# The remaining features' first-half product, formed once in pass 2 and added for chunk 1 by VectorE

## The chip, the cores and the metric

The kernel runs on one core of a Trainium2 chip. The metric is the device time of one execution in microseconds (us). Four engines work side by side: PE (TensorE, the matmuls), DVE (VectorE), ACT (ScalarE) and POOL (GpSimd), and SP starts most of the DMA transfers. Each engine runs its own instructions in order and waits on semaphores for the others.

## What is computed

The input x is 32 batches of 64 x 1024 float32, and four layers follow one another, each added to x. The change touches the second one, a gated MLP with an adapter (LoRA) chosen per batch:

```
gate = x @ W_gate.T + 0.5 * (x @ A_gate[l].T) @ B_gate[l].T      # F = 2752 features
up   = x @ W_up.T   + 0.5 * (x @ A_up[l].T)   @ B_up[l].T
act  = silu(gate) * up
x    = x + act @ W_down.T + 0.5 * (act @ A_down[l].T) @ B_down[l].T
```

The layers before and after it are a per-batch 64 x 64 product, a long convolution (S4D) and another per-batch 64 x 64 product with a bias.

## The kernel before

**Tiling.** The 32 batches are worked in two passes of 16 (`p` = 0, 1). A pass has two chunks of 512 columns (8 batches of 64 rows each; `c` = 0, 1). The 1024 elements over which a product sums are 8 blocks of 128, called halves `kh` = 0 and 1 of `KH` = 4 blocks. Of the 2752 features 21 groups of 128 are worked in `frame`, with a Strassen-like scheme of seven products `Q1` ... `Q7` on 2 x 2 blocks (halves by chunks); the remaining 64 features (`REST`) for gate and up together make one 128-column weight tile and are worked ahead of the frames.

**Float32 in parts.** Each operand is split into a high and a low float32r part: ACT copies the high part, DVE subtracts to get the low one. `split3` then needs three matmuls for each block of 128: high x high, high x low, low x high.

**Which x operands exist.** `form` makes seven operands of x per pass in `xop`. `Q1` is the first half of chunk 0, `Q2` its second half, `Q3` the second half of chunk 1, and `Q5` is the first half of chunk 1 minus the first half of chunk 0. The first half of chunk 1 itself is not held. `x_parts(c, kh)` says which operands add up to a half: chunk 0 needs `Q1` and `Q2`, chunk 1 needs `Q1` and `Q5` for the first half and `Q3` for the second. So `rest_main(p, 0)` has 24 matmuls of 512 columns and `rest_main(p, 1)` has 36.

**The start of a pass on each engine.** PE (function `pass_`): `rest_main(p, 0)`, the adapter units `unit(p, 0)` and `unit(p, 1)` (24 matmuls of 256 columns each, chunk 0), `unit(p, 2)` (36, chunk 1), `rest_lora(p, 0)` (8 matmuls), `unit(p, 3)` (36), `rest_main(p, 1)`, `rest_lora(p, 1)`, then `frame(p, 0)`. In pass 2 the sum of the remaining features' chunk 0 is in PSUM bank 1 and that of chunk 1 in bank 5; `unit(1, 0)` uses bank 0. All four units share one split buffer (`UNIT_HL`), so ACT can form unit u + 1 (`unit_hi`) only when PE has used unit u (`w_used`), and DVE follows with `unit_lo`. The raw weights of unit u + 2 are loaded by SP (four transfers of 128 KB, `load_unit`) when DVE has finished with unit u.

DVE (function `pass_`): in pass 2 it ends the pass before with two evacuations (`finish`, L1937), then `unit_lo` of units 0, 1 and 2, `t_unit` 0 and 1 (the adapters' results scaled and split, L1741 to L1751), `lr_lo_part` (L1730, wanted by `rest_lora`), `unit_lo` 3, `rest_out(p, 0)`, `t_unit` 2 and 3, `sums` and `a_low` for frame 0, `rest_out(p, 1)`, `ad_low`, `a_low`, and `frame`.

**The end of the remaining features.** When `rest_lora(p, c)` is done (`rest_done`), ACT takes silu of the gate rows (`rest_silu`, L897), and DVE multiplies with the up rows (`rest_out`, L1777) and splits the result into `act_rest` (L1779, L1781). `a_down(p, -1)` on PE uses it in frame 0 after `Q5`, and waits besides for `ad_low` (L1848).

**What SP does then.** `load_ad(p, 0)` waits for that `ad_low` (`ad_lo`), and behind it in SP's queue stand the four loads of frame 1's weights (`loads_of(p, 1)`, L464). In frame 0 DVE forms the `sums` of frame 1 (L1831 to L1838) when these have landed, and behind the sums, in order, the addition into `t5` that frees bank 2 (L1871, `ev`). PE's product `Q3` of frame 0 waits for that addition.

**Scratch tiles.** `u2`, `t5`, `u3`, `g0`, `g1` are [128, 512] float32. Between the passes `t5`, `u3`, `g0` and `g1` lie under one of the three operand buffers of the down projection, whose last reader is the down projection's last step on PE.

Of the kernel before, what the change touches and what calls it, by code (L numbers as in the profile page):

```python
# [6 lines left out]
ALU = mybir.AluOpType  # L7
ACT = mybir.ActivationFunctionType
# [4 lines left out]
P = 128  # L13
# [13 lines left out]
REST = F - NF * P  # L27
# [11 lines left out]
Q1, Q6, Q5, Q7, Q2, Q3, Q4 = range(NPROD)  # L39
# [59 lines left out]
def build(nc, x, lora, keys, length, w0, wgu, wrest, wd, wds, agu, ad, bgu, bd, log_dt, c_ri, log_ar, a_im,  # L99
          d_skip, w3, out):  # L100
    ctx = ExitStack()
    with ctx:
        def sem(name):
            return ctx.enter_context(nc.semaphore(name))
# [153 lines left out]
        rest_done = sem("rest_done")  # L258
        rest_mul = sem("rest_mul")
        rest_step = sem("rest_step")  # L260
        t_step = sem("t_step")
        t_ready = sem("t_ready")
        raw_in = [sem(f"raw_in{i}") for i in range(4)]
# [120 lines left out]
        def n_silu(p, f):  # L384
            return p * (2 * NF + 2) + 2 + 2 * f
# [466 lines left out]
        def _(act):  # L852
# [21 lines left out]
            def unit_hi(p, u, kh):  # L874
                buf = UNIT_RAW[u]
                act.wait_ge(w_in[buf], 16 * (RAW_PASS[buf] * p + {"rest": 1, 0: 4, 1: 5, 2: 8, 3: 9}[u]))
                if u == "rest":
                    if p:
                        act.wait_ge(*step_done(0, ND - 3))
                elif u == 0:  # L880
                    if p:
                        act.wait_ge(*step_done(0, ND - 2))
                else:
                    act.wait_ge(w_used, p * USED_PASS + 2 * u - 1 + kh)
                if u == "rest":
                    r, h, _ = rest_views(kh)
                    copy(h, r).then_inc(w_hi, 1)
                    return
                (r0, h0, _), (r1, h1, _) = unit_views(u, kh)
                copy(h0, r0)  # L890
                copy(h1, r1).then_inc(w_hi, 1)

            def rest_silu(p, c):
                act.wait_ge(rest_done, 2 * p + c + 1)
                if c == 1:
                    act.wait_ge(rest_mul, 2 * p + 1)
                act.activation(g0[0:REST, :], ps[0:REST, REST_BANK[p][c], :], ACT.Silu).then_inc(silu_done, 1)  # L897

            def lr_split(p):
                act.wait_ge(lr_in, 64 * (p + 1))  # L900
# [151 lines left out]
            def pass_(p):  # L1052
                first = p == 0
                if first:
                    l0_copy(0, 0)
                    unit_hi(0, "rest", 0)
                    l0_copy(0, 1)
                    unit_hi(0, "rest", 1)
                    l0_copy(0, 2)
                    unit_hi(0, 0, 0)  # L1060
                    l0_copy(0, 3)
                    form_hi(0, 0)
                    l0_copy(0, 4)
                    form_hi(0, 1)
                    l0_copy(0, 5)
                    unit_hi(0, 0, 1)
                    l0_copy(0, 6)
                    l0_copy(0, 7)
                else:
                    for u in ("rest", 0):  # L1070
                        for kh in range(2):
                            unit_hi(p, u, kh)
                if first:
                    form_hi(0, 2)
                for kh in range(2):
                    unit_hi(p, 1, kh)
                if first:
                    form_hi(0, 3)
                for kh in range(2):
                    unit_hi(p, 2, kh)  # L1080
                lr_split(p)
                for kh in range(2):
                    unit_hi(p, 3, kh)
                rest_silu(p, 0)
                if first:
                    form_hi(0, 4)
                act.wait_ge(w_used, p * USED_PASS + 8)
                a_split(p, 0, Q1)
                a_split(p, 0, Q6)
                act.wait_ge(w_used, p * USED_PASS + 9)  # L1090
                a_split(p, 0, Q5)
                a_split(p, 0, Q7)
                if first:
                    form_hi(0, 5)
                rest_silu(p, 1)
                xraw_free(act, p)
                ad_split(p, -1, None)
                a_split(p, 0, Q2)
                a_split(p, 0, Q3)
                if first:  # L1100
                    form_hi(0, 6)
                frame(p, 0, (1, 0), False)
                frame(p, 1, (1, 1), False)
                with act.Fori(0, NGRP - 1) as g:
                    frame(p, GRP * g + 2, (g + 1, 2), False)
                    frame(p, GRP * g + 3, (g + 2, 0), False)
                    frame(p, GRP * g + 4, (g + 2, 1), False)
                frame(p, NF - 1, (NGRP, 2), True)
                if first:

                    act.wait_ge(ws_stored, 16 * LEFT)
                    for q in range(NQ):
                        l0_copy(1, q)
                    down(0, {2: [lambda: form_hi(1, 0)], 5: [lambda: form_hi(1, 1)], 9: [lambda: form_hi(1, 2)],
                             11: [lambda: save_p1(0)], 14: [lambda: form_hi(1, 3)], 18: [lambda: form_hi(1, 4)],
                             24: [lambda: form_hi(1, 5)], 42: [form_last]})
                else:
                    down(1, {11: [lambda: save_p1(1)], 22: [sine_u], 23: [sine_u_quarter], 24: [sines_of_step],
                             26: [sine_v], 27: [exp_u], 29: [exp_v]})
# [42 lines left out]
        def _(pe):  # L1162
# [22 lines left out]
            def x_parts(c, kh):  # L1185

                return ((Q1,), (Q2,))[kh] if c == 0 else ((Q1, Q5), (Q3,))[kh]
# [20 lines left out]
                                        skip_group_check=True)  # L1208
                return ins

            def rest_main(p, c):
                buf = UNIT_HL["rest"]
                for kh in range(2):
                    pe.wait_ge(w_lo, p * W_PASS + UNIT_W["rest"] + kh + 1)
                    for i, m in enumerate(x_parts(c, kh)):
                        ins = split3(ps[:, REST_BANK[p][c], :], lambda k: whl[:, buf, 0, kh * KH + k, :],
                                     lambda k: whl[:, buf, 1, kh * KH + k, :],
                                     lambda k: xop[:, m, 0, k, :], lambda k: xop[:, m, 1, k, :], KH,
                                     kh == 0 and i == 0)
                if c == 1:  # L1220
                    ins.then_inc(w_used, 1)

            def rest_lora(p, c):
                bank = ps[:, REST_BANK[p][c], :]
# [150 lines left out]
            def pass_(p):  # L1375
                if p:

                    pe.wait_ge(x_lo, NPROD + 2)
                    pe.wait_ge(d_ev, n_evd(0, 8, 1))
                else:  # L1380
                    pe.wait_ge(x_lo, 2)
                    pe.wait_ge(l0_copied, 6)
                rest_main(p, 0)
                unit(p, 0)
                unit(p, 1)
                pe.wait_ge(x_lo, p * NPROD + 4)
                if p:
                    pe.wait_ge(d_ev, n_evd(0, 9, 0))
                unit(p, 2)
                rest_lora(p, 0)  # L1390
                unit(p, 3)
                if p:
                    pe.wait_ge(d_ev, n_evd(0, 9, 1))
                else:
                    pe.wait_ge(l0_copied, NQ)
                rest_main(p, 1)
                rest_lora(p, 1)
                frame(p, 0)
                with pe.Fori(1, NF) as f:
                    frame(p, f)  # L1400
                if p == 0:
                    pe.wait_ge(w0_ready, NQ + 1)
                    l0(1, 0)
                    pe.wait_ge(ev, n_ev(0, NF - 1) + 5)
                    l0(1, 1)
                    l0(1, 2)
                    a_down(0, NF - 1)
                    for q in range(3, 6):
                        l0(1, q)
                    pe.wait_ge(ev, n_ev(0, NF))  # L1410
                    l0(1, 6)
                    pe.wait_ge(t_ready, 10)
                    l0(1, 7)
                down(p)
# [59 lines left out]
        def _(dve):  # L1474
# [298 lines left out]

            def rest_out(p, c):

                dve.wait_ge(silu_done, n_silu(p, 0) - 1 + c)
                tt(u3[0:REST, :], g0[0:REST, :], ps[REST:P, REST_BANK[p][c], :], ALU.mult).then_inc(rest_mul, 1)  # L1777
                dve.wait_ge(rest_mul, 2 * p + c + 1)
                dve.tensor_copy(act_rest[0:REST, c, :], u3[0:REST, :]).then_inc(rest_step, 1)  # L1779
                dve.wait_ge(rest_step, 4 * p + 2 * c + 1)  # L1780
                tt(act_rest[REST:P, c, :], u3[0:REST, :], f32(act_rest[0:REST, c, :]),  # L1781
                   ALU.subtract).then_inc(rest_step, 1)
# [421 lines left out]
```

## Time and profile before

| | |
|---|---|
| time, median of 3 runs | 1714.29 us (1710.01 to 1715.8) |
| the profiled execution's own time | 1718.79 us, of which the span 1717.1 us |
| PE busy | 1656.9 us (96%), 8664 matmuls |
| DVE busy | 1266.4 us (74%) |
| ACT busy | 709.3 us (41%) |
| POOL busy | 460.5 us (27%) |
| mean granted TensorE clock | 0.986 of full speed |

The profile's tables are read so: a timeline row gives start, duration, engine, line, operation, tiles (written <- read), shape and count; neighbouring instructions of one line are merged into a row, and what stands in brackets is how long the engine sat idle before it and what released it. A matmul's row lasts some 0.15 us longer than its successor's start, since matmuls are pipelined and their ends are modelled: the steps between starts are what counts. All times are from the start of the span. The second pass begins at 792.6 us.

### The profile page before, as it was taken

To read this page: it belongs to the slowest core of one execution; us is meant where nothing else is said; L and a number is where in the kernel's file an instruction comes from. 1 tells how busy PE (TensorE), PEld (TensorE's weight loads), DVE (VectorE), ACT (ScalarE), POOL (GpSimd) and SP (SyncE) were. 2 spreads that over 40 slices of the span, in tenths; PEclk is the share of its full clock that TensorE was granted. 3 is DMA by queue.
4 is the path that set the end of the run, shared out by engine and by line. 5 is a ranking of instruction groups with operands and counts; after the bars stand their busy time and mean duration, and the time that the engine had idled before them with its cause. 6 is when DMAs were issued, how large, how long until landed. Compare 5 with 4: busy or idle time off the path is not lost.

```text
span 1717.1 us, 27107 instructions
## 1 busy us (share of the span) xinstructions
PE 1656.9 (96%) x8664; PEld 1420.6 (83%) x8664; DVE 1266.4 (74%) x1801; ACT 709.3 (41%) x1075; POOL 460.5 (27%) x525
## 2 busy tenths in 40 slices
PE   6899999999998998999999999999999999989998
PEld 6778888888887877888888888888887787879997
DVE  4877778777874875765777777777758987658887
ACT  4433333333332543433333333333334633346656
POOL 6135654444442010002121222222211100443330
PEclk9999999999999999999999999999999999999999
DMA  8545655554556687775333333333327877667744
GB/s 242 192 149 162 187 177 158 167 158 161 161 162 239 224 280 269 243 268 174 111 119 106 117 119 104 113 119 107 116 94 234 270 245 242 230 244 244 239 167 196
DMA packets 148090, 313.73 MB, mean 183 GB/s; under 512 B 18243, under 2 KB 42979, under 8 KB 146755
## 3 DMA queue, kind: packets, MB, share of 16 engines
q1 hardware_dynamic: 110578, 218.17, 39.2%
q0 software_dynamic: 20176, 63.43, 11.6%
q10 hardware_dynamic: 17280, 31.46, 4.9%
q8 instruction: 27, 0.44, 0.1%
q14 instruction: 29, 0.23, 0.0%
HBM read 249.78 MB, written 69.50 MB: 186 GB/s over the span
## 4 chain that ended last, share of the span: by engine, by line
PE 73%; DVE 11%; DMA 6%; issue 4%; POOL 2%; ACT 2%; SPq 1%; another core or an unknown queue 1%; ACTq 0%; DVEq 0%; POOLq 0%
PE ps L1168 55%; PE ps L1437 5%; PE ps L1206 4%; PE ps L1434 3%; DVE dhl L1915 3%; DMA ysub<-act_dram 2%; DMA draw<-in_bd,row_d 1%; PE ps L1466 1%; POOL wbd L658 1%; PE ps L1247 1%; PE ps L1245 1%; DVE draw L1927 1%; DVE xop L1819 1%; PE ps L1450 1%; ACT dhl L855 1%
## 5 line engine op out<-in xcount | busy, mean ns | idle before, releaser
L1168 PE MATMUL ps<-xop,aop_a 128*128 128x512 f32 x2016 | 474.4, 391 | 0.8 <-DVE aop_a L1842 0.8
L1168 PEld LDWEIGHTS ps<-xop,aop_a 128*128 128x128 f32 x2016 | 373.9, 188 | 75.3 <-issue 1.0
L1168 PE MATMUL ps<-dhl 128*128 128x512 f32 x1680 | 390.4, 393 | 8.5 <-DVE dhl L1915 8.4
L1168 PEld LDWEIGHTS ps<-dhl 128*128 128x128 f32 x1680 | 315.8, 189 | 80.2 <-DVE dhl L1915 14.9
L1168 PE MATMUL ps<-xop,aop_b 128*128 128x512 f32 x1512 | 368.7, 393 | 4.9 <-issue 3.1
L1168 PEld LDWEIGHTS ps<-xop,aop_b 128*128 128x128 f32 x1512 | 280.6, 190 | 60.4 <-issue 5.3
L855 ACT ACTIVATE dhl<-draw 128x1024 fp32r<-128x1024 f32 x156 | 164.6, 1059 | 264.8 <-PE ps L1168 155.1
L1915 DVE TENSOR_TENSOR dhl<-draw,dhl 128x1024 fp32r<-128x1024 f32 x156 | 189.8, 1221 | 78.2 <-ACT dhl L855 76.1
L658 POOL DMA_INDIRECT lb_raw<-in_bgu,row_b x168 | 176.9, 1053 | 76.5 <-issue 38.7
L672 POOL TENSOR_SCALAR row_b<-row_b 128x4 int32<-128x4 int32 x40 | 22.6, 566 | 529.4 <-DVE lb_hl L1859 529.4
L1842 DVE TENSOR_TENSOR aop_b<-raw,aop_b 128x512 fp32r<-128x512 f32 x84 | 61.4, 731 | 81.1 <-ACT aop_b L855 80.9
L855 ACT ACTIVATE aop_a<-asum 128x512 fp32r<-128x512 f32 x84 | 48.6, 625 | 171.0 <-DVE asum L1834 137.4
L1206 PEld LDWEIGHTS ps<-t_hl,lb_hl 128*128 128x128 f32 x672 | 97.6, 190 | 9.9
L1437 PE MATMUL ps<-ug,toep 128*128 128x192 f32 (+5 forms) x768 | 104.0, 286 | 0.0
L1437 PEld LDWEIGHTS ps<-ug,toep 128*128 128x128 f32 x768 | 103.7, 196 | 0.0
L1206 PE MATMUL ps<-t_hl,lb_hl 128*128 128x256 f32 x672 | 100.4, 282 | 0.0
L1884 DVE TENSOR_TENSOR g<-ps,u 128x512 f32<-128x512 f32 x42 | 29.0, 691 | 59.4 <-PE ps L1206 59.4
L1842 DVE TENSOR_TENSOR aop_a<-asum,aop_a 128x512 fp32r<-128x512 f32 x84 | 68.4, 852 | 2.7 <-ACT aop_a L855 2.7
L855 ACT ACTIVATE aop_a<-raw 128x512 fp32r<-128x512 f32 x84 | 52.6, 626 | 42.6 <-PE ps L1168 24.8
L843 POOL COPY ug<-x1s 128x256 f32 x64 | 42.1, 661 | 102.2 <-PE ps L1437 94.9
L968 ACT ACTIVATE g<-ps 128x512 f32<-128x512 f32 x42 | 25.1, 597 | 103.0 <-PE ps L1206 103.0
L1168 PE MATMUL ps<-xop,whl 128*128 128x256 f32 (+1 forms) x360 | 59.6, 326 | 7.6 <-DVE whl L1726 6.1
(240 smaller groups left out, 2307.9 us busy)
## 6 DMA issues: line engine op xcount, KB each, us to landing
raw<-in_wgu SPq DMA_DIRECT2D x168, 256.0 KB
draw<-act_dram SPq DMA_DIRECT2D x140, 256.0 KB
rtoep<-k_dram SPq DMA_DIRECT2D x64, 512.0 KB, 4.4
draw<-ws_dram SPq DMA_DIRECT2D x80, 256.0 KB
draw<-in_wd SPq DMA_DIRECT2D x76, 256.0 KB
ysub<-act_dram SPq DMA_DIRECT2D x60, 256.0 KB
wsum<-in_wds SPq DMA_DIRECT2D x20, 512.0 KB
act_dram<-t ACTq DMA_DIRECT2D x40, 256.0 KB, 2.1
```

Source lines behind the costliest of these rows:

```text
L658: pool.indirect_dma_start(out=dst, out_offset=None, in_=table, in_offset=bass.IndirectOffsetOnAxis(ap=index, axis=0)).then_inc(landed, 16)
L672: pool.tensor_scalar(mine, mine, 1.0, None, ALU.add).then_inc(row_next, 1)
L843: pool.tensor_copy(ug[:, j, :, :].rearrange("p l (c b) -> p l c b", c=NCH), x1h[:, :, :, :, g * URING + j]).then_inc(ug_ready, 1)
L855: return act.activation(dst, src, ACT.Copy)
L968: act.activation(g0[:, :], ps[:, BA, :], ACT.Silu).then_inc(silu_done, 1)
L1168: ins = pe.matmul(bank, wt, r, start=start and k == 0 and n == 0, stop=stop and k == nk - 1 and n == 2, skip_group_check=True)
L1206: ins = pe.matmul(bank[:, half * HT:half * HT + HT], tile[:, hl, 4 * c + 2 * half + g, :], t_hl[:, c, g, half, :], start=False, stop=stop ...
L1434: pe.matmul(y[:, d * B:], tile[:, j, block], u_hl[:, j, part, 0:n], start=d == 0 and m == 0, stop=False)
L1437: ins = pe.matmul(y[:, d * B:], toep[:, j, block], u[:, 0:n], start=False, stop=d == KB - 1)
L1842: tt(aop(i, 1), a_source(i), f32(aop(i, 0)), ALU.subtract).then_inc(a_lo, 1)
L1884: tt(g1[:, :], ps[:, BC, :], u2[:, :], ALU.add).then_inc(ev, 1)
L1915: tt(hl[:, 1, :, :], draw[s % RAW_RING][:, :, :], f32(hl[:, 0, :, :]), ALU.subtract).then_inc(d_lo, 1)
```

## The change

In pass 2 only, the product of the remaining features' weights with the first half of chunk 0's x (operand `Q1`) is no longer formed a second time for chunk 1. `rest_main(1, 0)` is cut in its two halves. After the first one (12 matmuls into bank 1) PE goes on with `unit(1, 0)`; ACT copies the whole bank, [128, 512], into `t5`; PE then waits for the copy (`rest_saved`) and adds the second half. `rest_main(1, 1)` leaves out the 12 matmuls of `Q1` and keeps `Q5` and `Q3`. When chunk 1's sum is done, DVE adds the saved gate rows into `t5` and the saved up rows into `u3`, two additions of [64, 512]; ACT's silu waits for the first and reads `t5`, and DVE's product waits for both and reads `u3`.

```diff
@@ scalar, rest_silu @@
-                act.activation(g0[0:REST, :], ps[0:REST, REST_BANK[p][c], :], ACT.Silu).then_inc(silu_done, 1)
+                src = ps[0:REST, REST_BANK[p][c], :]
+                if p and c:
+                    act.wait_ge(rest_sum, 1)
+                    src = t5[0:REST, :]
+                act.activation(g0[0:REST, :], src, ACT.Silu).then_inc(silu_done, 1)
@@ scalar, pass_ (behind unit_hi of "rest" and of unit 0, in pass 2) @@
+                    act.wait_ge(rest_first, 1)
+                    copy(t5[:, :], ps[:, REST_BANK[1][0], :]).then_inc(rest_saved, 1)
@@ tensor, rest_main @@
-            def rest_main(p, c):
+            def rest_main(p, c, khs=(0, 1)):
-                for kh in range(2):
+                for kh in khs:
                     pe.wait_ge(w_lo, p * W_PASS + UNIT_W["rest"] + kh + 1)
-                    for i, m in enumerate(x_parts(c, kh)):
+                    parts = (Q5,) if (p, c, kh) == (1, 1, 0) else x_parts(c, kh)
+                    for i, m in enumerate(parts):
@@ tensor, pass_ @@
-                rest_main(p, 0)
-                unit(p, 0)
+                if p:
+                    rest_main(p, 0, (0,)).then_inc(rest_first, 1)
+                    unit(p, 0)
+                    pe.wait_ge(rest_saved, 1)
+                    rest_main(p, 0, (1,))
+                else:
+                    rest_main(p, 0)
+                    unit(p, 0)
@@ vector, rest_out @@
+                up = ps[REST:P, REST_BANK[p][c], :]
+                if p and c:
+                    dve.wait_ge(rest_done, 2 * p + c + 1)
+                    tt(t5[0:REST, :], ps[0:REST, REST_BANK[p][c], :], t5[0:REST, :], ALU.add).then_inc(rest_sum, 1)
+                    tt(u3[0:REST, :], up, t5[REST:P, :], ALU.add).then_inc(rest_sum, 1)
+                    dve.wait_ge(rest_sum, 2)
+                    up = u3[0:REST, :]
                 dve.wait_ge(silu_done, n_silu(p, 0) - 1 + c)
-                tt(u3[0:REST, :], g0[0:REST, :], ps[REST:P, REST_BANK[p][c], :], ALU.mult).then_inc(rest_mul, 1)
+                tt(u3[0:REST, :], g0[0:REST, :], up, ALU.mult).then_inc(rest_mul, 1)
```

## Rows read from the trace of the kernel before

**Rows 1.** The page, part 4: the chain that ended last, share of the span by engine.

```profile
PE 73%; DVE 11%; DMA 6%; issue 4%; POOL 2%; ACT 2%; SPq 1%; another core or an unknown queue 1%; ACTq 0%; DVEq 0%; POOLq 0%
```

**Rows 2.** PE's timeline, 782 to 845 us: start, us, engine, line, operation, count.

```profile
792.60 8.65 PE L1168 MATMUL ps<-xop,whl 128*128 128x512 f32 x48
801.49 3.13 PE L1168 MATMUL ps<-xop,whl 128*128 128x256 f32 x24 [0.23 <-DVE whl L1726]
807.89 6.05 PE L1168 MATMUL ps<-xop,whl 128*128 128x256 f32 x36 [3.27 <-DVE whl L1726]
813.78 1.12 PE L1206 MATMUL ps<-t_hl,lr_hl 128*128 128x256 f32 x8
814.74 12.67 PE L1168 MATMUL ps<-xop,whl 128*128 128x256 f32 x72
...
828.20 8.35 PE L1168 MATMUL ps<-xop,aop_a 128*128 128x512 f32 x36
836.38 0.64 PE L1242 MATMUL ps<-act_rest,ad_hl 128*128 128x256 f32 x4
...
842.80 2.46 PE L1168 MATMUL ps<-xop,aop_b 128*128 128x512 f32 x10
```

**Rows 3.** DVE's timeline of the same stretch.

```profile
795.04 2.36 DVE L1937 TENSOR_TENSOR x0r<-ps,x0r 128x1024 f32<-128x1024 f32 x2 [6.67 <-remote]
...
798.32 0.42 DVE L1726 TENSOR_TENSOR whl<-wraw,whl 128x256 fp32r<-128x256 f32 x1
...
808.00 0.42 DVE L1726 TENSOR_TENSOR whl<-wraw,whl 128x256 fp32r<-128x256 f32 x1
...
812.33 1.23 DVE L1730 TENSOR_TENSOR lr_hl<-lr_raw,lr_hl 128x1024 fp32r<-128x1024 f32 x1
...
824.09 0.69 DVE L1842 TENSOR_TENSOR aop_a<-raw,aop_a 128x512 fp32r<-128x512 f32 x1
...
829.43 0.69 DVE L1777 TENSOR_TENSOR u<-g,ps 64x512 f32<-64x512 f32 x1
...
831.33 0.43 DVE L1848 TENSOR_TENSOR ad_hl<-ad_raw,ad_hl 128x256 fp32r<-128x256 f32 x1
...
838.90 0.69 DVE L1831 TENSOR_TENSOR asum<-raw 128x512 f32<-128x512 f32 x1
...
841.51 0.68 DVE L1871 TENSOR_TENSOR t<-ps,u 128x512 f32<-128x512 f32 x1
```

**Rows 4.** ACT's timeline of the same stretch.

```profile
793.39 1.34 ACT L855 ACTIVATE whl<-wraw 128x256 fp32r<-128x256 f32 x4 [5.82 <-issue]
799.92 0.72 ACT L855 ACTIVATE whl<-wraw 128x256 fp32r<-128x256 f32 x2 [5.19 <-PE ps L1168]
...
828.50 0.57 ACT L897 ACTIVATE g<-ps 64x512 f32<-64x512 f32 x1
...
831.80 0.58 ACT L855 ACTIVATE u<-ps 128x512 f32<-128x512 f32 x1
```

**Rows 5.** The chain that ended last, 775 to 850 us: the transfer ahead of unit 2.

```profile
804.05 2.15 DMA wraw<-in_agu
```

**Rows 6.** SP's timeline, 775 to 850 us: issues of transfers.

```profile
831.78 0.33 SPq L461 DMA_DIRECT2D ad_raw<-ad_of_batches  x1
```

**Rows 7.** PE's timeline around four other waits, at 44, 76, 222 and 1430 us.

```profile
47.53 4.55 PE L1168 MATMUL ps<-xop,whl 128*128 128x256 f32 x36 [2.35 <-DVE whl L1726]
...
90.86 4.61 PE L1168 MATMUL ps<-xop,aop_b 128*128 128x512 f32 x12 [3.08 <-issue]
...
226.33 4.41 PE L1168 MATMUL ps<-xop,aop_b 128*128 128x512 f32 x12 [1.78 <-DVE t L1871]
...
1436.61 3.78 PE L1168 MATMUL ps<-dhl 128*128 128x512 f32 x8 [2.92 <-DVE dhl L1915]
```

**Rows 8.** Stretches of PE: us, busy (matmuls), granted clock, DMA share, GB/s.

```profile
804.60:807.90 3.30, 0.03 (x2) 1.00 0.48 122
807.90:811.30 3.40, 3.40 (x16) 0.50 0.33 90
```

More of the change, by code:

```diff
@@ L260, in build @@
         rest_step = sem("rest_step")
+        rest_first = sem("rest_first")
+        rest_saved = sem("rest_saved")
+        rest_sum = sem("rest_sum")
         t_step = sem("t_step")
@@ L1221, in rest_main @@
                     ins.then_inc(w_used, 1)
+                return ins
             def rest_lora(p, c):
```

## Prediction

> **What bounds the kernel now.** I read the chain that ended last first: 73% of it is PE [rows 1]. So matmuls that go are worth their time only if PE does not then wait for something else. The change lies between 792 and 845 us, so next come PE's timeline there (where does it stand still, and for whom), then DVE's and ACT's (how long before PE's need is each operand there), and last the transfers. The reader is to see four things.
>
> First, unit 0's last low part is done at 798.32 + 0.42 = 798.74 us, its first one 0.68 us sooner, at 798.06 [rows 3], because DVE came out of a wait of 6.67 us only at 795.04 and had the evacuations to do. PE's 24 matmuls of the remaining features fill that time almost exactly: 792.60 + 24 x 0.227 = 798.05. (0.227 us is the step of a 512-column matmul: 836.38 - 828.20 over 36; a 256-column one steps by 0.12, from the 72 merged matmuls of 814.74 less 36 x 0.227 [rows 2].)
>
> Second, between unit 1 and unit 2 PE stands 3.27 us [rows 2]: unit 2's weights, whose transfers SP starts when unit 0's low parts are done, land at 806.2 [rows 5], and ACT and DVE need some 1.6 us more. The granted clock is 1.00 in the wait and 0.50, the lower of its two levels, in the 3.4 us behind it [rows 8]: 36 matmuls of unit 2 take 5.9 us (starts 807.89 to 813.78) where unit 3's 36 take 4.3.
>
> Third, that lower clock costs nothing today: `rest_lora` needs `lr_lo`, done at 812.33 + 1.23 = 813.56 [rows 3], and starts at 813.78 [rows 2].
>
> Fourth, in frame 0 PE is close behind DVE: `Q3` starts at 842.80 [rows 2] and needs the addition that ends at 841.51 + 0.68 = 842.19 [rows 3]. Back from there it is one chain without air: the sums start at 838.90, when the last of frame 1's weights has landed; its loads stand in SP's queue behind the transfer issued at 831.78 [rows 6], which waited for `ad_low`, done at 831.33 + 0.43 = 831.76; and that waited for the remaining features' result, started at 829.43 [rows 3].
>
> **The change part by part.**
>
> *Removed: 12 matmuls of 512 columns in `rest_main(1, 1)`.* 12 x 0.227 = 2.7 us, all on PE's path. Behind them PE finds the first weights of frame 0 ready: low part done at 824.78 [rows 3], while PE would arrive at 828.20 - 2.7 = 825.5. So -2.7 us. The Trainium skill (TensorE: Matmul & The Clock Gate, "Back-to-back issue gap") gives about 131 ns as the sustained spacing at 512 columns; by it the saving would be 1.6 us. The trace's own matmuls of this shape step by 227 ns, and the trace decides.
>
> *Moved: the second half of `rest_main(1, 0)`, 12 matmuls, behind unit 0.* The first half now ends at 792.6 + 2.7 = 795.3 us, and unit 0 still can't start before 798.06: a new PE wait of 2.7 us. Unit 0 ends at 801.2 as before, the other half runs to 804.0 and covers unit 1's splitting (0.23 us of wait [rows 2] goes), unit 1 ends at 806.9 instead of 804.6. Unit 2 can't start before 807.9, since its transfer hangs on unit 0's low parts alone. So the 2.7 us come out of the 3.27 us wait: zero up to unit 2. Its second half needs unit 1 done at 806.9, then ACT (0.7) and DVE (0.8): 808.5 against 808.42 now [rows 3]. DVE's `t_unit` 0 and 1 and `lr_lo` stand behind that, and so does `rest_lora`: +0.1 us.
>
> *Added: ACT's copy [128, 512], 0.58 us by the same copy at 831.80.* ACT is free from 794.7 to 799.9 [rows 4]; the copy is ready at about 796.1, and PE wants it at 801.2. Queued behind it on ACT is unit 1's high part, which waits for PE until 799.9 anyway. Nothing, and if that cover were gone, 0.6 us.
>
> *Added: two DVE additions [64, 512] ahead of silu and product of chunk 1.* The nearest row is the product itself, same shape and one operand in PSUM: 0.69 us, 0.72 with its step to the next [rows 3]. Today silu (828.50, 0.57 us [rows 4]) is done while DVE still forms the operands ahead. Now DVE does both additions (1.44 us), and silu, released by the first, runs beside the second and ends just about with it. So the product starts 1.4 us later relative to PE, and with it `ad_low`, SP's loads, the sums and the addition for `Q3`, while ACT's copies for `ad_low` and what follows come some 1.7 us later and still ahead of DVE. `a_down` has 4.6 us of room (836.38 against 831.76) and keeps 3.2. `Q3` had 0.6: the addition at 842.19 + 1.4 = 843.6, PE's start at 843.7, against 842.80, all relative to the end of `rest_lora`. That is +0.9 us. Bounds: 0 if the loads land sooner than a rigid shift says, +1.5 if the silu with its hand-overs comes wholly behind the additions.
>
> *The clock.* The new wait of 2.7 us may bring the lower level as the old one did. Of five waits of PE between 1.78 and 3.27 us, four were followed by it: 12 matmuls of 512 columns took 4.61 and 4.41 us instead of 2.9, eight took 3.78, and unit 2's 36 took 6.05; after the wait of 2.35 us 36 matmuls took 4.55 as usual [rows 2, 7]. One such stretch costs 1.5 us of PE. Behind the new wait it would lie on unit 0, the moved half and unit 1, and now that is not hidden: unit 1's end sets unit 2's second half and so `lr_lo`. And with `lr_lo` at 815.1 and unit 2 at full clock from 808.5 to 812.8, a second wait of 2.3 us stands ahead of `rest_lora`, with the same danger. Without the first one that second wait is 1.4 us (812.3 to 813.7), shorter than any of the five. The old lower stretch goes, for no gain.
>
> **The sum,** against the profiled execution's 1718.79 us (span 1717.1 and 1.7 around it): -2.7 + 0.1 + 0.9 = -1.7 us, 1717.1 us. That execution lies 4.5 us above the median of the runs, 1714.29; against the median the forecast is 1712.6 us.
>
> **The rivals.**
>
> *R1, one lower stretch.* The new wait lowers the clock once: -1.7 + 1.5 = -0.2 us, 1714.1. For it the four of five; against it that the wait rests on DVE's idle 6.67 us, whose releaser the profile calls "remote": if DVE comes sooner in most executions, unit 0 is ready at 795.3 and there is no wait.
>
> *R2, two lower stretches, the other side.* The wait before `rest_lora`, grown to 2.3 us by the first, brings a second one on unit 3 and `rest_main(1, 1)`: +1.3 us, 1715.6. It decides from the point where unit 1 ends a microsecond late.
>
> *R3, no wait at `Q3`.* If the loads or DVE keep their time, only +0.1 is given back: -2.6 us, 1711.7. Against it the chain of rows 3, and the 1.78 us that PE waited for this very addition, L1871, in a frame of pass 1 [rows 7].
>
> *R4, the removed matmuls were hidden.* Only if frame 0's first weights were late; they are 0.7 us early. 1714.3.
>
> **How the numbers follow.** Forecast 0.37, R1 0.20, R2 0.28, R3 0.10, R4 and others 0.05. The cases reach from 1711.7 to 1715.6. The runs of the kernel before scatter from 4.3 us below to 1.5 above their median, and lower stretches may fall elsewhere in the remaining 900 us; with about 2 us for that on either side the range is 1709.5 to 1717.5. This kernel's measurement can tell some 0.3%, 5.1 us, from no change. No case reaches that by itself; only scatter does, sooner on the fast side, where the forecast and two of the rivals lie: faster 0.09, same 0.86, slower 0.05.
>
> **What the profile would show.** PE with 12 matmuls fewer (8652); a PE wait of about 2.7 us ahead of unit 0, one of under 1.2 us ahead of unit 2 instead of 3.27, one of 1.4 ahead of `rest_lora`, and one of 0.9 ahead of `Q3` in frame 0, released by L1871; ACT's copy near 796 with PE never waiting for it; silu and product of chunk 1 starting 1.4 us later against the end of `rest_lora`. The granted clock from 798 to 820 us tells forecast, R1 and R2 apart. The prediction is wrong if unit 2 starts well before or after 807.9, if the wait at `Q3` exceeds 2 us, or if the time moves by over 5 us: then the change acts somewhere I have not looked.

## The result

| | before | after |
|---|---|---|
| median of 17 runs each | 1714.29 us (1709.91 to 1716.87) | 1708.67 us (1701.38 to 1713.72) |
| ratio, with its 95% interval | | 0.9966 (0.9955 to 0.9978) |
| the profiled execution's own time and span | 1718.79, 1717.1 us | 1713.72, 1712.2 us |
| mean granted clock of it | 0.986 | 0.989 |

The kernel became faster by 5.6 us at the medians; the ratio of 0.9966 is 0.34%. The forecast was 1712.6 us, -1.7, and the range ended at 1709.5: the time fell 0.8 us below it. The direction was right, the size not.

The page of the changed kernel, parts 1 and 4 (busy time and share; the chain that ended last):

```profile
PE 1650.6 (96%) x8652; PEld 1415.3 (83%) x8652; DVE 1268.2 (74%) x1803; ACT 709.7 (41%) x1076; POOL 461.2 (27%) x525
...
PE 71%; DVE 13%; DMA 8%; issue 3%; ACT 2%; POOL 1%; SPq 1%; ACTq 0%; DVEq 0%; POOLq 0%
```

Twelve matmuls fewer than the 8664 of before, and PE still carries the chain [rows 1].

PE's timeline of the changed kernel at the start of pass 2, to be held against [rows 2]:

```profile
794.77 11.42 PE L1177 MATMUL ps<-xop,whl 128*128 128x512 f32 x72
807.06 4.54 PE L1177 MATMUL ps<-xop,whl 128*128 128x256 f32 x36 [0.88 <-DVE whl L1744]
812.99 1.22 PE L1215 MATMUL ps<-t_hl,lr_hl 128*128 128x256 f32 x8 [1.39 <-DVE lr_hl L1748]
814.05 9.95 PE L1177 MATMUL ps<-xop,whl 128*128 128x256 f32 x60
823.83 1.12 PE L1215 MATMUL ps<-t_hl,lr_hl 128*128 128x256 f32 x8
824.79 8.35 PE L1177 MATMUL ps<-xop,aop_a 128*128 128x512 f32 x36
...
840.34 3.02 PE L1177 MATMUL ps<-xop,aop_b 128*128 128x512 f32 x12 [0.80 <-DVE t L1897]
```

The first row is 24 matmuls of the remaining features and 48 of units 0 and 1, in one stretch. Then PE waits 0.88 us ahead of unit 2 (3.27 before), 1.39 ahead of `rest_lora` (none before) and 0.80 ahead of `Q3` in frame 0 (none before). From the pass's first matmul to frame 0's it took 824.79 - 794.77 = 30.0 us; in the profile of before 828.20 - 792.60 = 35.6 us [rows 2].

DVE of the changed kernel, against [rows 3], and ACT's two new places, against [rows 4]:

```profile
794.08 2.36 DVE L1963 TENSOR_TENSOR x0r<-ps,x0r 128x1024 f32<-128x1024 f32 x2 [3.54 <-PE ps L1366]
...
797.35 0.42 DVE L1744 TENSOR_TENSOR whl<-wraw,whl 128x256 fp32r<-128x256 f32 x1
...
825.91 0.68 DVE L1798 TENSOR_TENSOR t<-ps,t 64x512 f32<-64x512 f32 x1
826.62 0.69 DVE L1799 TENSOR_TENSOR u<-ps,t 64x512 f32<-64x512 f32 x1
827.43 0.68 DVE L1803 TENSOR_TENSOR u<-g,u 64x512 f32<-64x512 f32 x1
...
839.60 0.68 DVE L1897 TENSOR_TENSOR t<-ps,u 128x512 f32<-128x512 f32 x1
```

```profile
797.71 0.60 ACT L858 ACTIVATE t<-ps 128x512 f32<-128x512 f32 x1 [1.55 <-PE ps L1177]
...
826.70 0.63 ACT L904 ACTIVATE g<-t 64x512 f32<-64x512 f32 x1 [1.51 <-DVE t L1798]
```

DVE waited 3.54 us ahead of its evacuations, for PE's last step of the pass before, where the profile of before has 6.67 us for "remote". Unit 0's low parts were done 3.0 us after the pass's first matmul (797.77 - 794.77), not 6.1. ACT's copy stood ready at 798.3, 3.5 us into the pass and before PE asked for it. The two additions are at 825.91 and 826.62, silu beside the second, the product at 827.43.

### The profile page after: what moved, and what is told of

The parts are those of the page before. It is cut to its first block, busy times and chain, and to the rows that moved or that the text cites. A ratio compares the mean times of both kernels' runs of the same rounds, so it can differ in the third digit from the quotient of the medians.

```text
span 1712.2 us, 27088 instructions
## 1 busy us (share of the span) xinstructions
PE 1650.6 (96%) x8652; PEld 1415.3 (83%) x8652; DVE 1268.2 (74%) x1803; ACT 709.7 (41%) x1076; POOL 461.2 (27%) x525
## 4 chain that ended last, share of the span: by engine, by line
PE 71%; DVE 13%; DMA 8%; issue 3%; ACT 2%; POOL 1%; SPq 1%; ACTq 0%; DVEq 0%; POOLq 0%
PE ps L1177 52%; PE ps L1455 5%; PE ps L1215 4%; DVE dhl L1941 3%; DMA ysub<-act_dram 3%; PE ps L1452 3%; DMA raw<-in_wgu 2%; DMA draw<-in_bd,row_d 1%; PE ps L1484 1%; POOL wbd L661 1%; PE ps L1259 1%; PE ps L1257 1%; DVE xop L1845 1%; DVE draw L1953 1%; PE ps L1190 1%
## 5 line engine op out<-in xcount | busy, mean ns | idle before, releaser
L858 ACT ACTIVATE aop_b<-raw 128x512 fp32r<-128x512 f32 x84 | 52.7, 627 | 33.9 <-PE ps L1177 30.7
```

Of the source, the lines that this page charges most:

```text
L858: return act.activation(dst, src, ACT.Copy)
```

## The experiments

The ratios are to the runs of the kernel before on the same chip, with 95% intervals; the microseconds are the ratio's distance from 1 times that kernel's median (1714.0, 1711.8, 1711.5 and 1712.9 us for e1 to e4, e5 to e8, e9 to e12 and e13 to e15). A set has 11 or 12 runs, e1 only 6 and e14 9; the kernel before has 26 to 35 in each of the four groups.

| run | ratio | us | first matmul of pass 2 to frame 0, us |
|---|---|---|---|
| e1 removal only | 0.9969 (0.9957 to 0.9981) | -5.3 | 32.0, with a lower stretch |
| e2 moved only | 0.9995 (0.9986 to 1.0004) | -0.9 | 32.7 |
| e3 the change without the additions | 0.9965 (0.9953 to 0.9976) | -6.0 | 31.6, with a lower stretch |
| e4 the change again | 0.9974 (0.9963 to 0.9986) | -4.5 | 30.0 |
| e5 the kernel before, as a run | 0.9984 (0.9968 to 1.0000) | -2.7 | 33.2 |
| e6 twelve matmuls more | 1.0026 (1.0010 to 1.0041) | +4.5 | 35.9 |
| e7 six matmuls fewer | 0.9983 (0.9968 to 0.9998) | -2.9 | 31.8 |
| e8 removal in pass 1 | 0.9988 (0.9976 to 1.0001) | -2.1 | 33.2 |
| e9 change, SP's order | 0.9980 (0.9967 to 0.9992) | -3.4 | 31.5, with a lower stretch |
| e10 change, rest_main(1, 1) split | 0.9993 (0.9978 to 1.0007) | -1.2 | 30.6 |
| e11 both | 0.9995 (0.9982 to 1.0007) | -0.9 | 30.8 |
| e12 the change, third | 0.9971 (0.9956 to 0.9985) | -5.0 | 30.9 |
| e13 the kernel before, as a run | 0.9997 (0.9983 to 1.0010) | -0.5 | 33.2 |
| e14 removal only, again | 0.9965 (0.9950 to 0.9980) | -6.0 | 32.0, with a lower stretch |
| e15 twelve more, again | 1.0006 (0.9994 to 1.0018) | +1.0 | 35.9 |

**The kernel before once more (e5, e13).** No edit.

> The kernel before, unchanged, as a run of its own: it says how far two sets of runs of one program lie apart, and gives a second profile of it. All theories: ratio 1.000. Theory S (the 6.67 us wait of DVE and the 3.27 us wait ahead of unit 2 were a chance of one profiled execution): unit 2 starts some 12.3 us after the pass's first matmul, as in the four other kernels, not 15.3. A theory that the kernel before always has that stall, and any change of PE's stream loses it: 15.3 us again.

> The kernel before as a run of its own, a second time (the first gave 0.9984). Theory O, that a set measured as a run of its own lies some 1.5 to 2 us under the common runs of the kernel before, whatever it holds: 0.998 to 0.999 again, and the change's three measurements (0.9966, 0.9974, 0.9971) are then about -3 us against it, near the -2.1 of the rows. Theory D, that a matmul in this place is worth nearly twice its PE time: 1.000.

PE's timeline of e5, and the one row of DVE ahead of the pass:

```profile
789.88 8.50 PE L1168 MATMUL ps<-xop,whl 128*128 128x512 f32 x48
798.61 3.13 PE L1168 MATMUL ps<-xop,whl 128*128 128x256 f32 x24 [0.23 <-DVE whl L1726]
802.08 4.55 PE L1168 MATMUL ps<-xop,whl 128*128 128x256 f32 x36 [0.33 <-DVE whl L1726]
808.55 1.22 PE L1206 MATMUL ps<-t_hl,lr_hl 128*128 128x256 f32 x8 [1.92 <-DVE lr_hl L1730]
809.60 12.67 PE L1168 MATMUL ps<-xop,whl 128*128 128x256 f32 x72
...
823.06 8.35 PE L1168 MATMUL ps<-xop,aop_a 128*128 128x512 f32 x36
...
837.66 2.91 PE L1168 MATMUL ps<-xop,aop_b 128*128 128x512 f32 x12
```

```profile
789.19 2.35 DVE L1937 TENSOR_TENSOR x0r<-ps,x0r 128x1024 f32<-128x1024 f32 x2 [3.54 <-PE ps L1354]
```

The waits are 0.23 and 0.33 us ahead of units 1 and 2 and 1.92 us ahead of `rest_lora`; `Q3` (the last row) has none, and DVE waited 3.54 us. So the 6.67 us, the 3.27 us ahead of unit 2, and the lower clock behind it belonged to one profiled execution: the other sixteen profiles of this study, whatever the kernel, have 3.5 us there. What held DVE in that one execution isn't shown. The span from the pass's start to frame 0 is 823.06 - 789.88 = 33.2 us. That is the base the change has to be held against, and the 5.6 us by which this way is shorter in the second of the first two profiles are 2.4 us stall (35.6 - 33.2) and 3.2 us change. (That the medians also differ by 5.6 us is chance: they don't rest on these two executions.) As a measurement, the same program came out at 0.9984 and 0.9997 of itself.

**Removal only (e1, e14).** The kernel before without the 12 matmuls, and with nothing in their place, so its result lacks them:

```diff
-                    for i, m in enumerate(x_parts(c, kh)):
+                    for i, m in enumerate((Q5,) if (p, c, kh) == (1, 1, 0) else x_parts(c, kh)):
```

> The kernel before, with the 12 matmuls of Q1 left out of rest_main(1, 1) and nothing else changed (the saved half is not added, so chunk 1 of the remaining features in pass 2 lacks it). Theory S, my sum: 12 x 0.227 = -2.7 us, ratio 0.9984. Theory M, that the moved half is what gave the gain beyond the sum: the same -2.7 here. Theory P, that the gain beyond the sum comes with any change of PE's stream (its place in time or in memory) and not from the order: -5 us or more already here, ratio 0.997.

> The kernel before without the 12 matmuls of Q1, again (chunk 1 of the remaining features in pass 2 lacks that half); its first measurement, 0.9969, had only six runs. By the rows -2.7 us against the copy of the kernel before of this call; theory O: 0.9970 here with 0.9985 for the copy; theory D: 5 us under the copy.

PE's timeline of e1, and the granted clock (0.50, the number behind the count in brackets) behind its wait:

```profile
792.66 8.50 PE L1168 MATMUL ps<-xop,whl 128*128 128x512 f32 x48
...
811.34 1.95 PE L1206 MATMUL ps<-t_hl,lr_hl 128*128 128x256 f32 x8 [1.94 <-DVE lr_hl L1730]
813.08 10.75 PE L1168 MATMUL ps<-xop,whl 128*128 128x256 f32 x60
...
824.62 8.35 PE L1168 MATMUL ps<-xop,aop_a 128*128 128x512 f32 x36
```

```profile
811.50:814.90 3.40, 3.40 (x17) 0.50 0.26 75
```

Behind 813.08 PE has 60 matmuls, 12 fewer than e5 behind 809.60. The span of 32.0 us contains a stretch at a granted clock of 0.50, 1.2 GHz, right behind the 1.94 us wait: the eight matmuls of `rest_lora` took 1.95 us instead of 1.22, and the 60 behind them 10.75 instead of the 9.95 of the changed kernel, 1.5 us together. Without that it is 30.5, which is 33.2 - 2.7: the rows give the removal its PE time. The measured -5.3 and -6.0 are twice that.

**Moved only (e2).** The changed kernel with `parts = x_parts(c, kh)` in `rest_main` and without the edits in `rest_silu` and `rest_out`.

> The changed kernel with its order (first half, unit 0, wait for ACT's copy, second half) but with all 36 matmuls in rest_main(1, 1) and without DVE's two additions; it computes the same as the kernel before. Theory S: 0 to +0.1 us, ratio 1.000, with the risk of +1.5 to +3 where the clock falls behind a wait ahead of unit 0. Theory M: -3 to -4 us, ratio 0.998, with the wait ahead of unit 2 shorter than 3.27 us and unit 2 starting sooner after the pass's start than the 15.3 us of before. Theory P: about -3 us too, by another way: no difference of order in the trace, only a shorter span elsewhere.

```profile
791.97 11.41 PE L1174 MATMUL ps<-xop,whl 128*128 128x512 f32 x72
804.11 4.55 PE L1174 MATMUL ps<-xop,whl 128*128 128x256 f32 x36 [0.73 <-DVE whl L1741]
810.19 1.22 PE L1212 MATMUL ps<-t_hl,lr_hl 128*128 128x256 f32 x8 [1.53 <-DVE lr_hl L1745]
...
824.71 1.55 PE L1174 MATMUL ps<-xop,aop_a 128*128 128x512 f32 x6
```

824.71 - 791.97 = 32.7 us, 0.45 us less than e5, and all of it is there by `rest_lora`: it starts 18.2 us into the pass instead of 18.7. The second half of the remaining features covers the splitting of unit 1's weights (there is no row between 791.97 and 804.11: the wait of 0.23 us is gone), so unit 1 ends sooner; unit 2's second half, DVE's work behind it, and `lr_lo`, follow. Measured it is -0.9 us, with an interval of -2.4 to +0.7: most of the 5.6 us doesn't come from the moved half.

**The change without the additions (e3), and the change again (e4, e12).** e3 is the changed kernel with silu and product reading PSUM as before, so its result lacks the saved half; e4 and e12 have no edit.

> The changed kernel without DVE's two additions: silu and product read PSUM as before (the saved half is copied and not added). Theory S: -2.6 us, ratio 0.9985, and no wait ahead of Q3 in frame 0 of pass 2. Theory M: -6 us, ratio 0.9965. If the additions cost the 0.9 us of my sum, this one is 0.9 us faster than the changed kernel.

> The changed kernel once more, on the same chip as the three partial ones, to compare with them. Theory S: -1.7 us, ratio 0.999; its first measurement: 0.9966 [0.9955, 0.9978], -5.6 us at the medians. If the first measurement holds, 0.9965 again; if it was a matter of chip or moment, nearer to 0.999. In its trace the wait of DVE ahead of the evacuations at the start of pass 2 is either short (3.5 us, as in the first profile of the changed kernel) or long (6.7 us, as in the profile of the kernel before): short in all profiles of all these kernels would say that the long one was a chance of one execution.

> The changed kernel on the chip of the last three, as their base. It measured 0.9966 and 0.9974 before; a copy of the kernel before measured 0.9984 against itself, so a set lies some 2 us off by itself. Theory S (-2.0 us by the rows of the clean profiles): 0.9988; a lasting extra gain: 0.997 again.

The rows of `Q3` in frame 0 of pass 2 and of `ad_low`, in e3:

```profile
836.60 3.06 PE L1174 MATMUL ps<-xop,aop_b 128*128 128x512 f32 x12 [0.17 <-DVE t L1887]
...
824.80 0.43 DVE L1864 TENSOR_TENSOR ad_hl<-ad_raw,ad_hl 128x256 fp32r<-128x256 f32 x1
```

and in e12, with the rows of `rest_lora`, frame 0 and `ad_low` (last):

```profile
810.58 1.21 PE L1215 MATMUL ps<-t_hl,lr_hl 128*128 128x256 f32 x8 [1.93 <-DVE lr_hl L1748]
...
822.37 8.35 PE L1177 MATMUL ps<-xop,aop_a 128*128 128x512 f32 x36
...
838.71 3.02 PE L1177 MATMUL ps<-xop,aop_b 128*128 128x512 f32 x12 [1.59 <-DVE t L1897]
...
826.91 0.43 DVE L1874 TENSOR_TENSOR ad_hl<-ad_raw,ad_hl 128x256 fp32r<-128x256 f32 x1
```

PE waits 0.17 us ahead of `Q3` without the additions, and 0.80, 0.88 and 1.59 us with them in the three profiles of the change. The additions' own share is steadier than these waits. `ad_low` starts 3.13 us after frame 0's first matmul in e3 (frame 0 at 821.67), as in e5, and 4.54 us after it in e12 and in the first profile of the change: 1.41 us later, the forecast's 1.4. What varies is the way from `ad_low` to the addition for `Q3`, which contains the loads: 10.24 us in e5 and 10.27 in the first profile of the change, 11.06 in e3 and 11.07 in e12. So 0.17 and 1.59 us, the two with the slow loads, are the pair to compare. As a time, e3 is 1.5 us faster than e4 of the same group, which is not clear of the noise (some 2 us on either side of each).

The chain that ended last, in the first profile of the changed kernel, runs through my fourth term:

```profile
829.75 1.82 DVE aop_b L1868 x3
831.59 5.29 DMA raw<-in_wgu
...
836.99 0.70 DVE asum L1857
...
839.69 0.61 DVE t L1897
```

The chain is: three low parts behind `ad_low`, the last of the loads in flight (5.29 us), the sums, the addition (L1897, L1871 of before), `Q3` at 840.34. One link is not the one I named: the last load is released by the three low parts, and not by the adapter's transfer ahead of it in SP's queue; both stand behind `ad_low`. e12 also shows what the first profile of the change did not: its transfer for unit 1 came later, PE waited 0.45 us ahead of unit 1 and 1.93 us ahead of `rest_lora`, which started 19.1 us into the pass (e5: 18.7, first profile of the change: 18.2). There the moved half's gain had turned into a loss of 0.5 us.

**More and fewer matmuls (e6, e15, e7).** e6 and e15 put 12 matmuls more into the kernel before, e7 takes six out:

```diff
+                    if (p, c, kh) == (1, 1, 0):
+                        split3(ps[:, REST_BANK[p][c], :], lambda k: whl[:, buf, 0, k, :],
+                               lambda k: whl[:, buf, 1, k, :],
+                               lambda k: xop[:, Q1, 0, k, :], lambda k: xop[:, Q1, 1, k, :], KH, True)
```

```diff
-                                     lambda k: xop[:, m, 0, k, :], lambda k: xop[:, m, 1, k, :], KH,
-                                     kh == 0 and i == 0)
+                                     lambda k: xop[:, m, 0, k, :], lambda k: xop[:, m, 1, k, :],
+                                     2 if (p, c, kh, i) == (1, 1, 0, 0) else KH, kh == 0 and i == 0)
```

> The kernel before with 12 more matmuls: the product of Q1 in rest_main(1, 1) is formed twice, the first time for nothing (the second starts the sum anew, the result is that of before). Theory S: +2.7 us (12 x 0.227), ratio 1.0016. Theory G, that PE time in this place counts double (5.3 us were gained for 12 removed): +5.3 us, 1.003. Theory C, that the extra gain comes from how the later waits of PE fall against the lower stretches of the clock, which any shift of what follows rearranges: not +5.3; anything from 0 to +4, and the mean granted clock moves by some 0.001 to 0.002 with it.

> The kernel before with the 12 matmuls formed twice, again. By the rows +2.7 us against the copy. Theory O: about 1.0005 to 1.001 against the common runs. Theory D: +5 us, 1.003 (the first time 1.0026).

> The kernel before with 6 matmuls fewer: of Q1 in rest_main(1, 1) only two of the four blocks (half of that product is left out). Theory S: -1.4 us, ratio 0.9992. Theory G: -2.7 us, 0.9984. Theory C: not half of the 5.3 us; between +1 and -4, with the granted clock telling the difference from -1.4.

```profile
785.21 8.50 PE L1168 MATMUL ps<-xop,whl 128*128 128x512 f32 x48
...
821.12 8.35 PE L1168 MATMUL ps<-xop,aop_a 128*128 128x512 f32 x36
```

821.12 - 785.21 = 35.9 us, 2.7 more than e5; e7 has 31.8, 1.4 less. The rows scale with the matmuls to a tenth of a microsecond (e7's result lacks the six). The times scatter around that: +4.5 and +1.0 for twelve more, -2.9 for six fewer.

**The same removal in pass 1 (e8).** The edit of e1 with `(0, 1, 0)`, so the result lacks that half in pass 1.

> The same 12 matmuls left out in pass 1 instead of pass 2 (rest_main(0, 1) without Q1; chunk 1 of the remaining features in pass 1 lacks that half). Theory S: -2.7 us at most, less where pass 1 stands still behind it anyway (it waits 2.1 us for a_down's operand and 3.1 us ahead of Q3 in frame 0, both set by other engines): -1 to -2.7, ratio 0.999. Theory G: up to -5.3. Theory C: anything from 0 to -6, since all later waits shift.

PE in pass 1, first e8, then e13 (the kernel before); the first row of each is unit 1:

```profile
37.48 3.13 PE L1168 MATMUL ps<-xop,whl 128*128 128x256 f32 x24 [0.23 <-DVE whl L1726]
...
63.91 8.41 PE L1168 MATMUL ps<-xop,aop_a 128*128 128x512 f32 x36 [2.13 <-DVE aop_a L1842]
...
85.78 4.61 PE L1168 MATMUL ps<-xop,aop_b 128*128 128x512 f32 x12 [3.02 <-DVE t L1871]
```

```profile
36.15 3.13 PE L1168 MATMUL ps<-xop,whl 128*128 128x256 f32 x24 [0.26 <-DVE whl L1726]
...
63.20 8.44 PE L1168 MATMUL ps<-xop,aop_a 128*128 128x512 f32 x36 [0.82 <-DVE aop_a L1842]
73.74 1.12 PE L1242 MATMUL ps<-act_rest,ad_hl 128*128 128x256 f32 x4 [2.10 <-DVE ad_hl L1848]
...
85.15 5.49 PE L1168 MATMUL ps<-xop,aop_b 128*128 128x512 f32 x12 [3.17 <-DVE t L1871]
```

PE waits 2.13 us for frame 0's first weights instead of 0.82, again 2.1 us ahead of `a_down`, and 3.0 us ahead of `Q3`. The two executions came to this stage at different times, so it has to be counted from unit 1: frame 0 starts 26.4 us behind it in e8 and 27.05 in e13, `Q3` 48.3 and 49.0. So of the 2.7 us some 0.6 to 0.7 arrive, and the rest is stood through in waits for DVE. Even these 0.6 are not clear: in the fifteen profiles whose pass 1 has all its matmuls and that are not e13, frame 0 starts 26.2 to 27.7 us behind unit 1. Measured e8 is -2.1 us, with -2.7 for the unchanged kernel in the same group.

**SP's order (e9).** The changed kernel, both passes:

```diff
-                sp.wait_ge(ad_lo, p * FB + 1)
-                load_ad(p, 0)
-                loads_of(p, 1)
+                loads_of(p, 1, ahead=True)      # A11 and A21 only
+                sp.wait_ge(ad_lo, p * FB + 1)
+                load_ad(p, 0)
+                loads_of(p, 1, ahead=False)     # A12 and A22
```

> The changed kernel with one change of order on SP, in both passes: the first two of frame 1's four loads (A11, A21) are started ahead of load_ad(p, 0), which waits for ad_low, instead of behind it. It tests the chain of my fourth term: additions, ad_low, loads, sums, addition for Q3. If that chain is what holds Q3, the wait of 0.8 us ahead of Q3 in pass 2 goes, and the one in pass 1 (3 to 5 us in the profiles) shrinks by 1 to 2 us: 1.5 to 3 us faster than the changed kernel. If Q3 waits for the additions themselves (engine order on DVE) and not for the loads, no gain.

SP's issues, then PE around `Q3`:

```profile
819.60 2.40 SPq L467 DMA_DIRECT2D raw<-in_wgu  x2
825.43 0.33 SPq L464 DMA_DIRECT2D ad_raw<-ad_of_batches  x1
```

```profile
835.04 2.91 PE L1181 MATMUL ps<-xop,aop_b 128*128 128x512 f32 x12
```

Two loads start 5.8 us ahead of the adapter's transfer, and `Q3` (835.04) follows the four matmuls before it without a wait. `ad_low` still starts 4.54 us after frame 0 (824.98 against 820.44), but from it to the addition for `Q3` it takes 8.4 us instead of 10.3. So the additions hold `Q3` in pass 2 only through the loads behind them; DVE's order alone doesn't. In pass 1 the wait ahead of `Q3` was 4.6 us, no shorter than the change's 3.3 to 5.3 us: there my expectation failed. The time, -3.4 us against -5.0 for the change in the same group, shows no gain (intervals of some 2 us on either side of each).

**rest_main(1, 1) split (e10), and both (e11).** The changed kernel:

```diff
                 unit(p, 2)
+                if p:
+                    pe.wait_ge(d_ev, n_evd(0, 9, 1))
+                    rest_main(p, 1, (0,))
                 rest_lora(p, 0)
                 unit(p, 3)
                 if p:
-                    pe.wait_ge(d_ev, n_evd(0, 9, 1))
+                    rest_main(p, 1, (1,))
                 else:
                     pe.wait_ge(l0_copied, NQ)
-                rest_main(p, 1)
+                    rest_main(p, 1)
```

> The changed kernel with rest_main(1, 1) cut in its halves as well: the 12 matmuls of Q5 go ahead of rest_lora(1, 0), the 12 of Q3 stay behind unit 3. The wait of 1.4 us ahead of rest_lora (1.9 in the kernel before), which the lower clock followed in two of the profiles, is covered. Theory S: -1.4 us against the changed kernel. Theory C (the gain beyond the sum is the clock's): -1.4 and up to -1 more, with a mean granted clock 0.0005 higher.

> Both of the two edits before on the changed kernel: the candidate for the fastest. Sum of the two: 3 to 4.5 us faster than the changed kernel, ratio to the kernel before about 0.995 by its measured time, 0.9965 by my sum of rows.

```profile
810.80 1.11 PE L1215 MATMUL ps<-t_hl,lr_hl 128*128 128x256 f32 x8
...
821.91 10.02 PE L1177 MATMUL ps<-xop,aop_a 128*128 128x512 f32 x36 [1.98 <-DVE aop_a L1871]
```

The wait ahead of `rest_lora` is gone, and PE has its work ahead of frame 0 done some 1.5 us sooner (`rest_lora` of chunk 1 starts 27.5 us into the pass instead of 29.1), but it then waits 1.98 us for DVE's first low part. Worse, that longer wait is followed by the lower clock: the granted clock is 0.62 in the 3.4 us behind it (e11: 0.71), and 36 matmuls take 10.02 us instead of 8.35 (in e11 10.04). A wait covered in one place came back in the next, and longer. Neither kernel beats the change: -1.2 and -0.9 us. The 3 to 4.5 us that I expected of both edits together did not come.

## Why the prediction was right or wrong

**The step that failed: the base of the moved half and of its wait.** I costed the pass's start from the one profile there was, and took DVE's 6.67 us "remote" wait for part of the kernel; only in R1 did I allow that DVE might come sooner. From it followed unit 0 not ready before 798.06, 5.5 us into the pass, the new 2.7 us wait of PE ahead of it, +0.1 us for the moved half, and the two rivals with the lower clock behind that wait, R1 and R2, together 0.48 of my chances. The runs showed unit 0's low parts done 3.0 us into the pass (first profile of the change), no wait of 2.7 us ahead of unit 0 in any profile of the change, and unit 2 starting 12.3 to 12.7 us into the pass and not 15.3. Of the lower stretches that R1 and R2 forecast the three profiles of the change have none; two kernels with the same order, e3 and e9, have one behind the wait ahead of `rest_lora`. What R1's last sentence said is what came: with DVE in time there is no wait ahead of unit 0. Two of my own signs of being wrong came true with it, unit 2's start and a time that moved by over 5 us. In the sum, though, this step is worth little (the moved half is -0.1 us in the mean of the three profiles, against +0.1): it had the mechanism wrong, but it isn't what took the time out of the range.

**Removed matmuls.** I forecast 12 x 0.227 = -2.7 us; the rows of e1 (without its lower stretch), e6 and e7 say -2.7, +2.7 and -1.4. Right. The 131 ns that the Trainium skill gives for this width (TensorE: Matmul & The Clock Gate, "Back-to-back issue gap") would have made it 1.6 us; no run here shows such a step.

**Moved half.** Forecast +0.1. The rows have -0.45 us in e2 and in two of three profiles of the change, and +0.5 in e12, where a transfer came later. The chain was one I had: unit 1's end, unit 2's second half, DVE's work, `lr_lo`, `rest_lora`. With unit 0 in time its first link comes 0.45 us sooner, where I had it 2.3 us later.

**ACT's copy.** Nothing, as forecast; ready at 798.3.

**The two additions.** Forecast +0.9. The mechanism is shown: `ad_low` comes 1.41 us later behind frame 0 with them than without, and PE waits for the addition ahead of `Q3`. The product started 1.4 us later behind the last `rest_lora`, as forecast: 827.43 - 823.83 = 3.6 us after its start, where before it was 2.2 (the product at 829.43 [rows 3], and `rest_lora` at 827.24). By the starts of PE's rows, from frame 0 to the row behind `Q3`, the cost is 1.1, 1.2 and 1.9 us in the three profiles of the change against e5, so somewhat more than I had. R3 (no wait at `Q3`) is excluded. One reading of mine was not in the rows: in the kernel before, the sums at 838.90 start without any idle time of DVE [rows 3], so that they waited for the last of the four loads is not shown there.

**The sum by rows** is taken against e5, from the pass's first matmul to the row behind `Q3`, by starts. It takes 840.41 - 789.88 = 50.5 us in e5 and as much in e13; 843.20 - 794.77 = 48.4, 48.5 and 50.1 us in the three profiles of the change. That leaves -2.1, -2.0 and -0.4, in the mean -1.5 us. My sum was -1.7. That they are so near is partly luck: the moved half and the additions were both off, in opposite directions, and the three profiles differ by as much as the sum. The time is another matter: the three measurements of the change average 0.9970, -5.1 us.

**Where the other 3.6 us are, as far as the runs tell.** Some of them are an offset: the unchanged kernel, measured as a run like the others, averages 0.9990, -1.6 us. Against it the change is -3.5 us, the removal (0.9967) -4.0 and the doubling (1.0016) +4.4, each with some +-2.3 us if the intervals are taken as independent. The rows' -1.5, -2.7 and +2.7 lie inside. Between removal and doubling, 24 matmuls apart, are 8.4 +-2.4 us where the rows have 5.4: at the edge.

A large part of offset and surplus goes along with the clock. The 126 runs of the kernel before in the four groups scatter too, and within a group the time is 1.3 us shorter for each 0.001 that a run's mean granted clock is higher (correlation -0.75). Within the change's own first set the runs of 1701 to 1703 us have 0.992 or 0.993, those of 1710 us and more 0.988 to 0.990. The kernel before has 0.988 as the common base, but 0.989 in both sets measured as runs of their own; 13 of the 15 experiments lie above their base, by up to 0.0014. Why is not known. If each set's mean time is corrected to its base's clock with the 1.3 us, an estimate, there are -0.8 us for the copies of the kernel before (e5, e13), -3.1 for the change (e4, e12), -3.1 for the removal and +3.1 for the doubling. Against the copies the change is then -2.3 us, and between removal and doubling are 6.2 us, each good to a microsecond or so; the rows have -1.5 and 5.4. So what is left beyond the rows is about a microsecond and not clear of the noise. That a matmul in this place counts double (theory G) isn't shown. What sets a run's clock stays open: whether the change raises it, or the sets happened to have it higher, these runs can't tell. One way from the kernel to the clock can be seen: in the eleven profiles with 1.65 us or more of wait ahead of `rest_lora`, four have a lower stretch behind it (e1, e3, e9, e14), and none of the three with 1.4 to 1.5 us, two of them profiles of the change, has. At 1.5 us for a stretch, four in eleven are half a microsecond on average: argued, not shown.

**The range.** The second thing that failed was the allowance for scatter, 2 us on either side of the cases. The same program measured 0.5 and 2.7 us below itself, and single runs of one kernel spread over 12 us. With 2.7 us instead of 2 below the lowest case the range would have reached to 1709.0, still above the 1708.67 measured.

## What to carry to other kernels

A wait in a profile that is longer than anything the program's order explains ("remote", or a releaser long done) should be costed both ways before the sum is built on it: here one execution's stall invented a rival, hid a gain and shifted every start behind it. A matmul taken off a busy PE gave just its step between starts, in pass 2; in pass 1, where PE waits for DVE at three places behind them, the same twelve gave 0.7 us of 2.7 at most. Two executions are compared from a common event of the stage, and not from the start of the span. And an edit that is small against the spread of runs wants the unchanged kernel measured in the same way beside it, since here a set of runs lay 0.5 to 2.7 us off by itself; the mean granted clock of each run, put beside its time, told much of that apart.

## What was not expected of the hardware

The first profile of the kernel before had DVE idle for 6.67 us at a place where all sixteen others have 3.5 us; PE's matmuls ran on meanwhile. The lower clock came in 4 of 11 cases behind waits between 1.65 and 1.94 us ahead of `rest_lora`, in none of three behind 1.4 to 1.5 us there, and behind both waits of 1.98 us that e10 and e11 have ahead of frame 0. The same wait of the same program had it in one execution and not in another: ahead of `a_down` in pass 1 the kernel before waits 2.10 us in e13 as in e5, and behind it the granted clock (the number behind the count in brackets) was 0.53 and 1.00; first e13, then e5:

```profile
73.70:77.00 3.30, 3.26 (x10) 0.53 0.60 142
```

```profile
74.10:77.40 3.30, 3.27 (x16) 1.00 0.57 142
```
